# Growing a triangular inverse by a ScalarE copy instead of a VectorE addition, with z read from its accumulator and a new loop order and bank layout

### What does this kernel compute?

```python
q, k, v = (_short_conv(h @ w, conv) for w, conv in ((wq, conv_q), (wk, conv_k), (wv, conv_v)))  # 4 taps, silu
g = (h @ f_a @ f_b).reshape(bsz, seq, H, HD) + dt_bias.reshape(H, HD)
g = -jnp.exp(A_log)[:, None] * jax.nn.softplus(g)
beta = jax.nn.sigmoid(h @ b_w)
def step(St, inp):                       # q, k normalised; S0 = 0; scanned over the tokens
    qt, kt, vt, gt, bt = inp
    St = St * jnp.exp(gt)[..., None]
    err = jnp.einsum('bhk,bhkv->bhv', kt, St)
    St = St + bt[..., None, None] * kt[..., None] * (vt - err)[..., None, :]
    return St, jnp.einsum('bhk,bhkv->bhv', qt, St)
og = o * sigmoid(h @ g_a @ g_b)          # then an RMS norm, times onorm_w, and @ wo
```

### What was edited?

- The weights Zm of levels 1 to 4 hold the identity in their odd columns (written once, before the loop) and the copy of Z in the even ones. The product Y so contains the old odd blocks of invT already, and a ScalarE copy (`take_inverse`) puts the sum into invT, where VectorE's `grow_inverse` added before.
- ScalarE's `take_z` and the tile zp are gone. VectorE clips z straight from the accumulator, adding dt_bias in the same instruction, and reads the accumulator again for the maximum. z's bank is 2, in which nothing else is kept.
- The order of work of TensorE, ScalarE, GpSimd and VectorE within a step is new, as is the bank table. Some waits are new and some are gone. In a full step silu of q now stands behind `decays`, apart from the other two silus and the tanh.

```diff
@@ before the loop
-                    for s in range(1, LEVELS - 1):
-                        eng.memset(Zm[s][:, :, :], 0.0).then_inc(ready, 1)
+                    eng.memset(Zm[5][:, :, :], 0.0).then_inc(ready, 1)
...
+                    for s in range(1, LEVELS - 2):
+                        eng.tensor_copy(Zm[s][:, :, :], id32[:, :].unsqueeze(1).to_broadcast([P, C, QUART]))
@@ banks (name: bank for even and odd heads)
-            BK = {"G": (0, 0), "K0": (4, 4), "K1": (5, 5), "K2": (5, 5), "K3": (5, 5), "L0": (2, 2), "L1": (1, 1), "L2": (2,
-                  2), "L3": (4, 4), "L4": (4, 4), "L5": (0, 0), "L6": (3, 3), "O": (4, 4), "S0": (5, 5), "S1":
-                  (5, 5), "S2": (5, 5), "S3": (2, 2), "W0": (5, 5), "W1": (2, 2), "W2": (5, 5), "W3": (5, 5),
-                  "Y1": (0, 0), "Y2": (2, 2), "Y3": (2, 2), "Y4": (3, 3), "Y5": (5, 5), "Y6": (1, 1), "Z1":
-                  (2, 2), "Z2": (0, 0), "Z3": (5, 5), "Z4": (2, 2), "Z5": (0, 0), "Z6": (0, 0), "ZS": (5, 5),
-                  "pd": (0, 0), "pk": (3, 3), "pkt": (2, 2), "pq": (3, 3), "pss": (4, 4), "pv": (1, 1), "pvt":
-                  (0, 0), "pz": (0, 0)}
+            BK = {"G": (0, 0), "K0": (1, 1), "K1": (3, 3), "K2": (3, 3), "K3": (0, 0), "L0": (4, 4), "L1": (1, 1), "L2": (3,
+                  3), "L3": (5, 5), "L4": (4, 4), "L5": (5, 5), "L6": (4, 4), "O": (1, 1), "S0": (4, 4), "S1":
+                  (4, 4), "S2": (5, 5), "S3": (0, 0), "W0": (4, 4), "W1": (3, 3), "W2": (3, 3), "W3": (0, 0),
+                  "Y1": (0, 0), "Y2": (5, 5), "Y3": (4, 4), "Y4": (0, 0), "Y5": (3, 3), "Y6": (1, 1), "Z1":
+                  (4, 4), "Z2": (3, 3), "Z3": (3, 3), "Z4": (5, 5), "Z5": (5, 5), "Z6": (3, 3), "ZS": (0, 0),
+                  "pd": (0, 0), "pk": (5, 5), "pkt": (4, 4), "pq": (3, 3), "pss": (0, 0), "pv": (1, 1), "pvt":
+                  (4, 4), "pz": (2, 2)}
@@ ScalarE
-                    def take_z(t):
-                        eng.activation(zp[:, :], bk("pz", t)[:, :], ACT.Identity,
-                                       bias=HP[:, head(t), 3 * KS:HPN]).then_inc(ev["zp"], 1)
+                    def take_inverse(s, t):
+                        eng.activation(blocks(flat(invT), s)[:, :, 1, :], packed(bk(f"Y{s}", t), s), ACT.Copy).then_inc(ev[f"ic{s}"], 1)
@@ VectorE
                     def clip_z(t):
-                        eng.tensor_scalar(zc[:, :], zp[:, :], SOFTPLUS_MAX, None, ALU.min).then_inc(ev["zc"], 1)
+                        eng.tensor_scalar(zc[:, :], bk("pz", t)[:, :], HP[:, head(t), 3 * KS:HPN], SOFTPLUS_MAX,
+                                          ALU.add, ALU.min).then_inc(ev["zc"], 1)
                     def softplus_max(t):
-                        eng.tensor_tensor(r[:, :], r[:, :], zp[:, :], ALU.max).then_inc(ev["smax"], 1)
+                        eng.scalar_tensor_tensor(r[:, :], bk("pz", t)[:, :], HP[:, head(t), 3 * KS:HPN], r[:, :],
+                                                 ALU.add, ALU.max).then_inc(ev["smax"], 1)
-                    def grow_inverse(s, t):
-                        o_ = blocks(flat(invT), s)[:, :, 1, :]
-                        eng.tensor_tensor(o_, o_, packed(bk(f"Y{s}", t), s), ALU.add).then_inc(ev[f"up{s}"], 1)
@@ TensorE's order, an example of its waits
                         if on(i + 4):
+                            after(eng, "smax", i + 3)
                             project_z(i + 4)
...
                         if on(i + 2):
                             after(eng, "gk4", i + 2)
-                            after(eng, "gq4", i + 2)
-                            after(eng, "zp", i + 4)
                             level(5, i + 2)
@@ ScalarE's order of a step, the silus
                         if on(i + 3):
                             table(SILU_TANH)
-                            after(eng, "halo", i + 3)
                             silu_k(i + 3)
...
+                        if on(i + 3):
+                            table(LN_EXP)
+                            decays(i + 3)
+                        if full(i + 3):
+                            table(SILU_TANH)
+                            silu_q(i + 3)
```

More of the change, by code:

```diff
@@ L760, in step @@
                     def step(i):
+                        if on(i + 1):
+                            after(eng, "y5pc", i + 1)
+                            z_product(6, i + 1)
+                        if full(i):
+                            after(eng, "zqa", i)
+                            out_sums(i)
+                        if on(i + 2):
+                            after(eng, "lev1", i + 2)
+                            z_product(1, i + 2)
+                        if on(i + 1):
+                            after(eng, "rc0", i + 1)
+                            after(eng, "zc6", i + 1)
+                            after(eng, "qev1", i + 2)
+                            y_product(6, i + 1)
+                        if on(i + 2):
+                            after(eng, "gq1", i + 2)
+                            after(eng, "gk1", i + 2)
+                            level(2, i + 2)
+                        if on(i + 2):
+                            after(eng, "zc1", i + 2)
+                            y_product(1, i + 2)
+                        if on(i + 1):
+                            after(eng, "y6c", i + 1)
+                            solve(0, i + 1)
                         if on(i + 4):
@@ L838, in step @@
                             state(2, i + 1)
+                        if has_q(i + 4): project(0, 0, i + 4)
+                        if full(i):
+                            after(eng, "nout", i)
+                            out_product(0, i)
                         if on(i + 2):
[L840 to L843, removed]
+                            after(eng, "lev6", i + 2)
+                            after(eng, "qev6", i + 2)
+                            after(eng, "gk6", i + 2)
+                            turn_keys(i + 2)
+                        if on(i + 2):
+                            after(eng, "tr4", i + 2)
+                            after(eng, "st2", i + 1)
+                            z_product(5, i + 2)
                         if on(i + 1):
@@ L846, in step @@
                             errors(3, i + 1)
[L847 to L853, removed]
+                        if has_q(i + 4): project(0, 1, i + 4)
+                        if full(i + 1):
+                            after(eng, "vt3", i + 4)
+                            output(0, i + 1)
+                        if on(i + 3):
+                            after(eng, "ktc", i + 2)
+                            turn_values(i + 3)
+                        if full(i + 1): output(1, i + 1)
+                        if on(i + 4):
+                            after(eng, "zc5", i + 2)
+                            project(1, 0, i + 4)
                         if on(i + 1):
@@ L856, in step @@
                             solve(3, i + 1)
-                        if full(i): out_product(1, i)
+                        if full(i + 1): output(2, i + 1)
                         if full(i + 1):
@@ L1032, in step @@
                         if on(i + 1):
+                            after(eng, "iasm", i + 1)
+                            take_lower5(i + 1)
+                        if on(i + 3):
+                            after(eng, "projk2", i + 3)
+                            take_proj(1, i + 3)
+                        if on(i + 1):
+                            after(eng, "z6", i + 1)
+                            take_z_product(6, i + 1)
+                        if full(i + 2):
+                            after(eng, "zqa", i)
+                            query_squares(i + 2)
+                        if full(i):
+                            table(LN_EXP)
+                            after(eng, "zss", i)
+                            out_norms(i)
+                        if on(i + 2):
+                            after(eng, "z1", i + 2)
+                            take_z_product(1, i + 2)
+                        if on(i + 1):
+                            after(eng, "y6", i + 1)
+                            take_cross6(i + 1)
+                        if on(i + 2):
+                            after(eng, "y1", i + 2)
+                            take_inverse(1, i + 2)
+                        if on(i + 1):
                             after(eng, "w0", i + 1)
                             take_solution(0, i + 1)
+                        if full(i):
+                            table(LN_EXP)
+                            after(eng, "zln", i)
+                            out_rsqrt(i)
+                        if on(i + 3):
+                            table(SILU_TANH)
+                            after(eng, "halo", i + 3)
+                            silu_v(i + 3)
+                        if on(i + 2):
+                            after(eng, "z2", i + 2)
+                            take_z_product(2, i + 2)
+                        if on(i + 3):
+                            table(SILU_TANH)
```

(92 more changed lines are left out.)

427 lines of the change are left out of this document (156 added, 271 removed).

### What does the profiler show before the change?

How to read it: one execution, slowest core, us unless ns; L and a number is a source line. 1 busy time by engine, 2 the same in 40 slices (tenths; PEclk the granted TensorE clock), 3 DMA queues, 4 the chain that set the end, 5 groups by cost and what they waited for, 6 DMA issues and landing times. The chain is left out here.

```text
span 3090.0 us, 168584 instructions; the slowest of 8 cores (3057.7 to 3090.0 us)
## 1 busy us (share of the span) xinstructions
PE 2915.5 (94%) x75464; PEld 2009.5 (65%) x75464; DVE 2441.5 (79%) x6025; ACT 2068.3 (67%) x4827; POOL 1794.0 (58%) x2906
## 2 busy tenths in 40 slices
PE   6799999999999999999999999999999999999977
PEld 4466666677666666666666676666666666666633
DVE  3688888888888777887787787789999999999711
ACT  3577776677777666676676676677677777777521
POOL 1366666666666555665666665566666666666500
PEclk9799999999999889999999999999999999999878
DMA  6000000000000000000010010000100110000000
GB/s 145 26 21 21 21 20 19 19 22 22 21 21 21 16 19 19 20 26 26 23 28 26 25 28 24 28 25 28 29 27 27 29 29 27 26 28 23 10 0 7
DMA packets 140912, 79.11 MB, mean 26 GB/s; under 512 B 27536, under 2 KB 138640, under 8 KB 140192
## 3 DMA queue, kind: packets, MB, share of 16 engines
q1 hardware_dynamic: 139632, 66.16, 7.8%
q0 software_dynamic: 560, 2.16, 0.2%
HBM read 67.76 MB, written 0.52 MB: 22 GB/s over the span
## 5 line engine op out<-in xcount | busy, mean ns | idle before, releaser
L1201 POOL TENSOR_TENSOR KB<-KB,tot 128x256 f32<-128x256 f32 x768 | 535.0, 697 | 937.7 <-PE bank L677 472.0
L624 PE MATMUL bank<-hn,w_qkv 128*128 128x512 f32 (+1 forms) x1280 | 649.7, 589 | 15.2 <-DMA w_qkv<-in_L_attn_wv_dram 12.1
L1284 DVE SCALAR_TENSOR_TENSOR acc<-bank,HP,acc 128x511 f32<-128x511 f32 (+2 forms) x864 | 636.3, 736 | 3.2 <-ACT hnew L925 3.0
L1335 DVE TENSOR_TENSOR QKF<-QKF,tot 128x256 f32<-128x256 f32 (+1 forms) x768 | 527.5, 687 | 6.1
L677 PEld LDWEIGHTS bank<-QKF,KB 128*32 128x32 f32 x16384 | 182.5, 113 | 273.1 <-DVE QKF L1335 196.9
L918 ACT ACT_TABLE_LOAD x261 | 334.9, 1283 | 12.4 <-PEq L56 8.5
L1016 ACT ACTIVATE U<-bank,nD 128x128 f32<-128x128 f32 x512 | 188.3, 368 | 172.1 <-PE bank L733 171.9
L698 PEld LDWEIGHTS bank<-inv,Am 32*32 32x32 f32 x16384 | 184.5, 108 | 176.8 <-DVE inv L1343 99.9
L1194 POOL TENSOR_TENSOR tot<-tot 128x128 f32<-128x128 f32 (+4 forms) x640 | 283.7, 443 | 10.0
L677 PE MATMUL bank<-QKF,KB 128*32 128x16 f32 (+1 forms) x16384 | 235.9, 190 | 22.9 <-issue 5.6
L698 PE MATMUL bank<-inv,Am 32*32 32x16 f32 x16384 | 238.3, 182 | 17.7 <-issue 8.7
(11 more groups left out here) (226 smaller groups left out, 6432.8 us busy)
## 6 DMA issues: line engine op xcount, KB each, us to landing
w_qkv<-in_L_attn_wv_dram SPq DMA_DIRECT2D x128, 128.0 KB, 2.2
w_qkv<-in_L_attn_wk_dram SPq DMA_DIRECT2D x128, 128.0 KB, 2.2
w_fb<-in_L_attn_f_b_dram SPq DMA_DIRECT2D x128, 64.0 KB, 1.9
w_qkv<-in_L_attn_wq_dram SPq DMA_DIRECT2D x64, 128.0 KB, 2.3
w_o<-in_L_attn_wo_dram SPq DMA_DIRECT2D x32, 128.0 KB, 2.0
w_s<-in_L_attn_w_dram SPq DMA_DIRECT2D x3, 1024.0 KB, 11.9
xs<-in_L_attn_x_dram POOLq DMA_DIRECT2D x1, 2048.0 KB, 16.1
w_gb<-in_L_attn_g_b_dram SPq DMA_DIRECT2D x32, 64.0 KB, 1.8
```

Source lines behind the costliest of these rows:

```text
L624: mm = eng.matmul(bk("p" + "qkv"[n_], t)[:, first:], w_qkv[t % 2][:, n_, k, :], hn[:, k, tok], start=(k == 0), stop=(k == KD - 1))
L1201: eng.tensor_tensor(e_, e_, t_.to_broadcast([P, GROUP // (2 * m), m]), ALU.mult).then_inc(ev[f"gk{s}"], 1)
L1284: tell(eng.scalar_tensor_tensor(dst, bk("p" + x_, t)[:, 0:GROUP - sh], w_, dst, ALU.mult, ALU.add), f"{x_}t{j}")
L1335: tell(eng.tensor_tensor(o_, o_, t_.unsqueeze(1).to_broadcast([P, nf, GROUP // (2 * m), m]), ALU.mult), f"gq{s}")
```

### How fast was the old version?

| | before |
|---|---|
| median of 3 runs | 3092.55 us (3074.57 to 3097.96) |
| profiled execution | 3091.74 us, span of its slowest core 3090.0 us |
| spans of the 8 cores | 3057.7 to 3090.0 us |
| granted TensorE clock, by core | 0.955 to 0.968 |
| TensorE busy (products) | 2915.5 us, 94% |
| TensorE busy (weight loads) | 2009.5 us, 65% |
| VectorE busy | 2441.5 us, 79% |
| ScalarE busy | 2068.3 us, 67%, of which 261 table loads 334.9 us |
| GpSimd busy | 1794.0 us, 58% |

### Faster or slower?

The edit cost 3.1% of the run time.

| | before | after |
|---|---|---|
| median | 3084.68 us (4 runs, one more than above) | 3202.27 us (4 runs, 3167.58 to 3229.1) |
| ratio | | **1.0311, 95% interval 1.0270 to 1.0352** |
| profiled execution (span) | 3091.74 us (3090.0) | 3167.58 us (3165.8) |
| TensorE busy, products | 2915.5 us | 2908.5 us |
| VectorE busy | 2441.5 us, 6025 instructions | 2468.6 us, 5517 instructions |

The change made the kernel 3.1% slower. Two of the four runs after had one die at a lower clock, which is why the median lies further out than the ratio; the ratio leaves them out.

What follows compares the result with a forecast made beforehand. TensorE was taken as nearest limit in the first three groups, VectorE beside it in the last. 3092 us less 51 for VectorE's saving plus 10 for table loads gave 3051, predicted as 3050 us, range 2970 to 3130.

Steps and rivals of the forecast that it cites:

- the new order gives and takes about as much: Loop over 128 head steps: the new order of work was taken to gain about what it costs, adding nothing to the sum.
- VectorE's saving of 0.8 us a step: VectorE, each head step: loses four additions of 0.219 us; clip and maximum read the accumulator; saves about 0.8 us.
- A half of 0.8 us reaches the end.: Loop over 128 head steps: half of VectorE's saving was to shorten the kernel, 0.4 x 128 = 51 us.
- nearest limit: By busy time, TensorE in the first three groups (673.0 of 700 us), VectorE beside it in the last (665.0 of 750).
- Two table loads more in a full step, 82 us: ScalarE, 32 full steps: query's silu cut off adds two 1.283 us loads each, +82 us, some 10 us given back.
- The strongest way to the other side: z's product fills a bank across steps; waits of 0.5 us a step, more low clock: 3156 us; slower by over 1%: 0.26.

Runs made afterwards that it cites:

- another kernel with the same first three groups: The changed kernel with the low part of the softplus moved back behind start_inverse in every step, full steps included; 1.0338 of the kernel before.

### Why was the prediction wrong?

The forecast was 3050 us, 1.1% under the 3084.68 us measured before, with a range of 2970 to 3130 us; the kernel became 3.1% slower (interval 2.7 to 3.5%).

**The main cause is the new order of the engines' queues, with its bank table.** With the old operations in the new order and banks the kernel took 1.0385 (1.0307 to 1.0463) of the time before; with ScalarE's copy alone in the old order it took 1.0108. The prediction priced the order at nothing ("the new order gives and takes about as much"). That is the step that failed. The loss lies in the first three groups, 20.41 to 21.03 us a step on the slowest cores (20.25 to 21.04 in the mean over the cores), and in the two steps in which the full steps begin, 43.6 to 53.6 us. A full step stayed at 26.8 us.

**How the order costs, as far as shown.** With the old operations put in the new order VectorE was busy 18.00 us a step instead of 16.63. Two instructions with two SBUF inputs make 0.88 us of that: the start of the keys went from a median of 675 to 1239 ns and the low part of the softplus from 680 to 1097 ns. They now start while GpSimd is reading SBUF and end 0.54 to 0.56 us after it does, one behind the other, right ahead of the work that the product of level 1 waits for. Moving the second of them out of that stretch, in the first three groups only, brought the ratio from 1.0311 to 1.0215, and the mean step of the cores from 21.04 to 20.76 us; another kernel with the same first three groups had 20.66 us. So between a third and a half of the loss is this one place. How much of it is the waiting beside GpSimd and how much the 0.68 us that the instruction takes anyway, no run separates.

**VectorE's saving of 0.8 us a step.** The prediction took four additions of 0.219 us off VectorE and added 0.10 us for the clip, which was to take the 0.74 us of a tap (one term of the convolution, read from the accumulator) instead of 0.64 us. In the first three groups VectorE became busier, 17.36 for 16.63 us a step. The additions did go (with them put back it was 18.17 us). The clip cost more than counted: I took 0.64 us, a mean over all groups, but it mixes two values. In the first three groups the clip took 414 ns from SBUF, in the full steps it took 1258 ns:

```profile
L1293 DVE TENSOR_SCALAR zc<-zp x29: 1256/1258/1260, 2118.1 to 2871.5; 128x512 f32<-128x512 f32 x29
```

From the accumulator, and with the addition of dt_bias, it took 709 ns in both. The Trainium skill (VectorE: DVE Perf Modes, "Why PSUM operands drop a tier") says that a float32 operation with an operand in PSUM runs at the basic rate, where one from SBUF can use both read ports; the 414 and 709 ns agree with it. The rest of the saving went mostly to the waits beside GpSimd. In the full steps VectorE did become less busy, by (736.46 - 694.08)/30 = 1.41 us a step, more than forecast, and the step did not get shorter.

**"A half of 0.8 us reaches the end."** With the copy alone in the old order VectorE was busy 16.03 us a step instead of 16.63 and the step did not move, 20.44 for 20.41 us; full steps grew by 0.83 us, in which the transposes wait for ScalarE's copy. In the new order, putting the addition back made a step 0.25 us longer and a full step 0.40 us on the slowest cores, 0.12 and 0.34 us in the mean over the cores, with overlapping intervals of the ratios. The mean share of busy time, from which I took "nearest limit", says nothing on which of the waits ends last.

**Two table loads more in a full step, 82 us.** The count was right (64 loads of 1.283 us more, 82.1 us). Whether they cost the 10 us that I put down is not shown. With the old operations in the new order, these loads among them, a full step took 27.26 us for 26.80, which is 0.46 us for order, banks and loads together; in the changed kernel the new operations give that back.

**The strongest way to the other side** was waits of 0.5 us a step from the fuller banks, with more time at the low clock, and 3156 us. The size was near (0.62 us a step in the first three groups), the mechanism is at most partly so. Going back to a copy of z changed nothing, but z's bank stayed reserved in that run too; giving level 3 another bank, so that it need not wait for a tap of the next head, moved the time by 0.4%, within the intervals. The time at the low clock did grow: of the 752 steps that all cores make in the first three groups, 526 had the full clock throughout before and 408 after.

**Left open.** With both repairs, the low part of the softplus moved and level 3 in another bank, the kernel is still at 1.0173. The lower clock is a part of the loss and not the whole of it: within the steps at full clock the median went from 19.53 to 20.03 us, where the mean of all steps grew by 0.79 us. Whether the lower clock follows from the longer waits or something else lowers it, no run separates. Nor was the rest split between the queue order of each engine and the bank table, as the two are tied to each other by the waits. And the 10 us in the two steps at which the full steps begin are there in every kernel with the new order (mean over the cores 51 to 55 us, for 45 before and 44 with the copy alone); what holds them up was not looked for.

### What carries over to other kernels?

A new loop order is an operation with a price: before crediting an engine with saved instructions, look up in the timeline which instruction of the neighbour engine will stand beside each of the long ones, and which product waits behind them. A placement can be right in one part of a loop and wrong in another (here moving one instruction was worth -0.3 us a step in one part and +1.4 us in the other), so read and place by stage; a mean over both parts can be a time that no instruction ever took (0.64 us for the clip, which took 0.41 or 1.26 us). When a change bundles an order and an operation, put each alone on the chip first: here the new order alone cost 3.85%, and the operation was worth 0.1 to 0.25 us a step in the new order and nothing in the old one.

### What did the runs show of the hardware that I had not expected?

A VectorE instruction with two float32 inputs of 128x512 in SBUF, 0.68 us by itself, took 1.10 to 1.24 us when GpSimd had started reading SBUF first, and ended 0.54 to 0.56 us after GpSimd did. VectorE's busy time contains this wait: nothing of it shows as idle time. The other way round, a GpSimd instruction on 128x256, 0.61 us at its shortest, took 1.54 us beside two such VectorE instructions in a row. VectorE instructions with one input from the accumulator were not touched (737 ns for 735).
